# Softmax maxima moved in four copies instead of two, and the attention operands sent at other places of the DMA queue

**Trace summary.** How to read it: one execution, slowest core, us unless ns; L and a number is a source line. 1 busy time by engine, 2 the same in 40 slices (tenths; PEclk the granted TensorE clock), 3 DMA queues, 4 the chain that set the end, 5 groups by cost and what they waited for, 6 DMA issues and landing times.

```text
span 534.0 us, 10361 instructions
## 1 busy us (share of the span) xinstructions
PE 452.2 (85%) x3156; PEld 275.4 (52%) x3156; DVE 397.3 (74%) x1322; ACT 280.7 (53%) x525; POOL 237.8 (45%) x334
## 2 busy tenths in 40 slices
PE   3679668897799899998998899999999997588990
PEld 3646356676664344443432344544544453577980
DVE  4699656889765488888899789889899646445544
ACT  1656797675245344364633478668788662112330
POOL 4220015999730078786844115124066546022760
PEclk9978779999989999999998699999999988679996
DMA  8991000000000632255672003215255001112115
GB/s 348 367 367 53 1 1 1 2 2 0 1 8 0 119 103 100 79 171 147 186 175 33 3 2 89 66 32 142 73 181 198 35 20 43 27 51 72 53 45 167
DMA packets 31374, 47.58 MB, mean 89 GB/s; under 512 B 3612, under 2 KB 21340, under 8 KB 30412
## 3 DMA queue, kind: packets, MB, share of 16 engines
q1 hardware_dynamic: 29352, 43.99, 27.2%
q0 software_dynamic: 1248, 2.59, 1.5%
q10 hardware_dynamic: 720, 0.34, 0.2%
HBM read 27.59 MB, written 19.12 MB: 87 GB/s over the span
## 4 chain that ended last, share of the span: by engine, by line
PE 49%; DVE 22%; issue 11%; ACT 7%; POOL 6%; DMA 4%; SPq 1%; DVEq 0%; POOLq 0%; ACTq 0%
PE ps L1959 6%; DVE arena L1313 5%; PE ps L2065 3%; PE ps L1843 3%; PE ps L1895 3%; PE ps L1867 3%; PE ps L1897 3%; PE ps L2074 3%; PE ps L1832 3%; PE ps L1945 3%; PE ps L1670 2%; DVE st L476 2%; DVE arena L1282 2%; PE ps L1758 2%; PE ps L1940 1%
## 5 line engine op out<-in xcount | busy, mean ns | idle before, releaser
L1313 DVE CUSTOM_DVE_ANT_0 arena<-ps,const 128x512 bf16<-128x512 f32 (+3 forms) x256 | 110.5, 486 | 4.4 <-PE ps L1867 4.4
L867 ACT ACTIVATE arena<-ps 128x256 f32<-128x256 f32 (+3 forms) x128 | 85.1, 703 | 35.4 <-PE ps L1945 34.5
L609 POOL TENSOR_TENSOR arena<-arena 128x512 f32<-128x512 f32 x32 | 46.5, 1454 | 54.8 <-DVE arena L1282 54.7
L1867 PE MATMUL ps<-arena 48*128 48x128 bf16 (+3 forms) x256 | 51.2, 312 | 8.6 <-DVE arena L1313 6.9
L1959 PE MATMUL ps<-arena 128*32 128x512 f32 (+3 forms) x512 | 50.3, 458 | 0.4 <-ACT arena L867 0.4
L1945 PE MATMUL ps<-arena 51*128 51x128 bf16 (+3 forms) x256 | 48.8, 307 | 0.0
L1867 PEld LDWEIGHTS ps<-arena 48*128 48x128 bf16 x256 | 17.1, 95 | 53.4 <-DVE arena L1313 32.1
L1940 PE MATMUL ps<-bconst 64*128 64x64 bf16 x512 | 43.0, 194 | 0.1
L894 ACT ACTIVATE arena<-arena 128x512 f32<-128x512 f32 x32 | 20.2, 630 | 38.5 <-DVE arena L1282 37.6
L937 ACT ACTIVATE arena<-ps 128x512 f32<-128x512 f32 x23 | 13.7, 597 | 45.6 <-PE ps L2065 45.6
L1093 DVE SCALAR_TENSOR_TENSOR arena<-ps,mixw,arena 128x511 f32<-128x511 f32 (+2 forms) x48 | 33.2, 743 | 5.7 <-ACT arena L745 5.6
(11 more groups left out here) (268 smaller groups left out, 1085.3 us busy)
## 6 DMA issues: line engine op xcount, KB each, us to landing
slots_x<-arena SPq DMA_DIRECT2D x1, 8910.0 KB, 39.9
arena<-expert_weights SPq DMA_DIRECT2D x32, 256.0 KB, 3.6
qk_parts<-arena SPq DMA_DIRECT2D x48, 128.0 KB, 2.7
arena<-qk_parts SPq DMA_DIRECT2D x52, 96.0 KB, 2.3
arena<-moe_in SPq DMA_DIRECT2D x4, 1025.0 KB, 5.0
moe<-moe_in SPq DMA_DIRECT2D x1, 1936.0 KB, 13.7
arena<-slots_x SPq DMA_DIRECT2D x18, 66.0 KB, 1.9
arena<-qk_parts SPq DMA_DIRECT2D x4, 288.0 KB, 6.3
```

The costliest lines, as they stand in the source:

```text
L609: pool.tensor_tensor(yacc[:, ts], yacc[:, ts], pr[:, i % 2, :], ALU.add).then_inc(sem("yacc"), 1)
L867: act.activation(pt[:, u % 4, :, 0:n], ps[:, 4 + 2 * k:6 + 2 * k, 0:n], ACT.Exp, scale=ATT_SCALE).then_inc(sem("probs"), 1)
L1313: v.tensor_tensor_reduce(out=junk[:, done % 2, 0:n], in0=ps[:, k, col:col + n], in1=w["mask"][:, (3 - qt) * P:4 * P], scale=1.0, scalar=3 ...
L1867: mm = pe.matmul(ps[:, k, col:col + n], qaug[lo:lo + KR, b % 2, 2 * g + j // 2, qt * P:(qt + 1) * P], kaug[lo:lo + KR, b % 2, 2 * g + j // ...
```

**Starting point.**

| | us |
|---|---|
| median of 3 runs | 536.91 (535.93 to 540.2) |
| the profiled execution, its own time | 535.93 |
| its span in the trace | 534.0 |

**Reference program.**

```python
for e in range(E):                       # layer 0, dense over all tokens
    h = silu(xs @ w1[e].T + b1[e]); x2 = h @ w2[e].T + b2[e]; x3 = xs @ w3[e].T + b3[e]
    y = y + sum(x2 * x3 * mask_e)
...
q = rope(q); k = rope(k)                 # layer 1, 16 heads, head width 8
scores = einsum('bhqd,bhkd->bhqk', q, k) / sqrt(8); scores = where(causal, scores, -inf)
attn = softmax(scores) @ v
```

**Modification.** The order of the maxima rows goes back to head by head, so that each of the four heads of a step has its own copy of three rows (64 counts of the semaphore instead of 32). `max_parts(0)` leaves the dense loop of GpSimd, where it stood before the last addition, and becomes the first thing behind that loop. The parts of queries and keys go out at other dense steps, both tensors of a part together, and the first relayout stands after spread 23 instead of 24.

```diff
-        mres = ar.take(16).rearrange("p (q a l) -> p q a l", q=4, a=2)
-        mpc_rows = ar.take(2 * 48, BF16).rearrange("p (k q c) -> p k q c", k=2, q=4)
-        mpc = mpc_rows.rearrange("p k q (l i a) -> p k q a l i", l=2, i=3)
+        mres = ar.take(16).rearrange("p (q j) -> p q j", q=4)
+        mpc = ar.take(2 * 48, BF16).rearrange("p (k q j i) -> p k q j i", k=2, q=4, j=4)
...
-        PARTS_AFTER = {20: ((0, 0, 0),), 21: ((0, 1, 0),), 22: ((0, 0, 1), (0, 1, 1)), 23: ((0, 0, 2), (0, 1, 2)),
-                       28: ((1, 0, 0),), 30: ((1, 1, 0),), 31: ((1, 0, 1), (1, 1, 1), (1, 0, 2), (1, 1, 2))}
+        PARTS_AFTER = {18: ((0, 0),), 20: ((0, 1),), 21: ((0, 2),), 28: ((1, 0),), 30: ((1, 1),), 31: ((1, 2),)}
...
-                for n, a, part in PARTS_AFTER.get(i, ()):
-                    parts_out(sp, n, a, part)
-                if i == 24:
+                for n, part in PARTS_AFTER.get(i, ()):
+                    parts_out(sp, n, 0, part)
+                    parts_out(sp, n, 1, part)
+                if i == 23:
                     relayout(sp, "aug_first0", 0, slice(0, 2))
...
-                for hh in range(2):
-                    lo = HALF * hh + KR
-                    sp.dma_start(qaug[lo:lo + 3, b % 2, 2 * g:2 * g + 2, :], mT[6 * hh:6 * hh + 6, s % 2, :])\
+                for j in range(4):
+                    lo = HALF * (j % 2) + KR
+                    sp.dma_start(qaug[lo:lo + 3, b % 2, 2 * g + j // 2, :], mT[3 * j:3 * j + 3, s % 2, :])\
                         .then_inc(sem(f"m_rows{s % 2}"), 16)
...
             for i in range(32):
...
-                if i == DENSE - 1:
-                    max_parts(0)
...
             for it in range(-1, 15):
-                if it >= 0:
-                    max_parts(it + 1)
+                max_parts(it + 1)
...
-                            act.wait_ge(sem(f"m_rows{s % 2}"), 32 * (s // 2))
+                            act.wait_ge(sem(f"m_rows{s % 2}"), 64 * (s // 2))
...
-                                      mpc_rows[:, s % 2, qt, :], identb)
+                                      mpc[:, s % 2, qt].rearrange("p j i -> p (j i)"), identb)
...
-                    pe.wait_ge(sem(f"m_rows{s % 2}"), 32 * (s // 2 + 1))
+                    pe.wait_ge(sem(f"m_rows{s % 2}"), 64 * (s // 2 + 1))
```

More of the change, by code:

```diff
@@ L572, in last_part @@
                 pool.tensor_tensor(pc[:, a, 2, :], qk[:, a, :], pc[:, a, 1, :], ALU.subtract).then_inc(sem("parts"), 1)
[L574 to L586, removed]
             ln_rstd(pool, 2, B - 1)
@@ L620, in _, with max_parts @@
                                        ALU.mult).then_inc(sem("wog"), 1)
+            def max_parts(s):
+                k = s % 2
+                pool.wait_ge(sem("mx"), 16 * (s + 1))
+                pool.tensor_copy(mpc[:, k, :, :, 0], mx[:, k]).then_inc(sem("m_parts"), 1)
+                pool.wait_ge(sem("m_parts"), 4 * s + 1)
+                pool.tensor_tensor(mres[:, :, :], mx[:, k], mpc[:, k, :, :, 0], ALU.subtract).then_inc(sem("m_parts"), 1)
+                pool.wait_ge(sem("m_parts"), 4 * s + 2)
+                pool.tensor_copy(mpc[:, k, :, :, 1], mres[:, :, :]).then_inc(sem("m_parts"), 1)
+                pool.wait_ge(sem("m_parts"), 4 * s + 3)
+                pool.tensor_tensor(mpc[:, k, :, :, 2], mres[:, :, :], mpc[:, k, :, :, 1], ALU.subtract)\
+                    .then_inc(sem("m_parts"), 1)
             def router_input(b, step):
```

**Outcome.** Slower: a run takes 1.0% more time than it did.

The changed kernel takes 542.46 us (median of 12 runs, 539.13 to 545.82), the kernel before 537.0 us beside it (12 runs): ratio 1.0102, 95% interval 1.0073 to 1.0132, or 5.5 us more. The profiled execution after took 539.82 us with a span of 538.0 us, some 2.6 us under its own median. So the two traces differ by 4.0 us, less than the medians; the point "Trace and medians" further down shows where.

What follows compares the result with a forecast made beforehand. TensorE was taken to bound the dense stage, with VectorE close behind, and attention too, the in-order SyncE queue taking part in both. 536.9 + 2.5 + 2 + 0.6 = 542.0 us, range 537 to 547.

Steps and rivals of the forecast that it cites:

- a spread held in an in-order queue: Dense stage, SyncE queue: spread 19 starts at about 232.7 instead of before 229.97, lands at 236.3; VectorE stalls 2.6 us.
- The dense term: Dense stage: the late spread 19 stalls VectorE, which feeds TensorE; taken as +2.5 us.
- some tenths for spread 22: Dense stage: spread 22, behind the last parts, may add some tenths of a microsecond.
- The hand-over: Hand-over to attention: GpSimd's last addition before the first maxima and four issues, 1.3 + 1.5 us later; 2 us stays.
- The step on the short steps of attention: Steady attention: four issues and landing end half a microsecond late; longer steps hide it, +0.6 us over few short steps.
- The earlier relayout saves nothing: Dense stage: moving the relayout earlier gains no time, since no wait for it shows.

**Why the prediction was right, and which terms were off.**

- **Forecast and result.** The forecast was 542.0 us from 536.9 us, by three terms: 2.5 us in the dense stage, 2 us at the hand-over to attention, 0.6 us in the steps of attention. Measured were 542.46 us against 537.0 us. The stretches of the trace give 3.15, 1.59 and 1.04 us for the three, together 5.8 us. Two terms were too small and one too large, and the third arose at another place than forecast. So the way and the main mechanism were right, but that the total came within half a microsecond is in part luck; the interval of the ratio alone is 1.6 us wide to each side.

- **Main cause: a spread held in an in-order queue.** The forecast said that the expert weights of step 19 (spread 19) would start only behind the first six part writes, at about 232.7, land at 236.3 and stall VectorE by 2.6 us. The spread started at 232.90, and VectorE's multiplication began at 237.46 after 3.73 us of waiting, where it had begun at 233.71. This made 3.15 us of the loss. With the same parts sent one place later, behind spread 19, the loss of the dense stage went away wholly (49.79 us from step 17 to step 31, against 49.80 before and 52.95 after the change). With nothing but the places of the parts and the relayout changed, the dense stage was 3.7 us longer and the kernel took 1.0088 of the time of before. The Trainium skill, "DMA: Bandwidth & Descriptors", section "Anatomy of one DMA — SWDGE (gpsimd) path", says that a wait on a semaphore happens on the sequencer that issues the DMA, before it is dispatched. The queue here is that of SyncE, and the trace agrees: after spread 18 nothing left the queue for 8.7 us, though spread 19 needs nothing of the parts and left by 224.18 where it stood ahead of them.

- **The dense term was mis-sized: the landing took longer.** The forecast took the median of 3.6 us from issue to landing. The two spreads that left together behind the six writes landed after 4.5 and 5.1 us. With the late start of 0.2 us this put VectorE's multiplication 3.8 us behind its place instead of 2.6 us. VectorE then took back 0.66 us up to the next one (4.50 us between the two before the change, 3.84 us after), and 3.15 us were left. Why the landing took longer was not shown by a run of its own: in the kernel with the parts behind spread 19 the spread that followed the same six writes left alone and landed in 3.8 us, and spread 19 before the change in 3.3 us. The forecast also named some tenths for spread 22 and then did not add them to its 2.6 us; the 1.40 us that VectorE waited for that spread did not reach TensorE.

- **The half clock cost nothing here.** TensorE's stop of 2.25 us put step 19 2.41 us late. Then the granted clock was 0.50 and 0.65 in the next 4 us (1.2 GHz for a part of it, 1.00 before the change), and step 19 to step 20 took 4.25 us instead of 3.06 us. That looks like a second cost, but the next step was set by VectorE: its layer norm of that stretch ended as long after its multiplication as at full clock (5.47 us to the products of step 21 in both). And with only the parts and the relayout moved, TensorE stood still for 2.81 us, kept the full clock of 2.4 GHz, and the dense stage lost more, 3.7 us. The Trainium skill, "TensorE: Matmul & The Clock Gate", section "What's actually happening", has the throttled state as the default and activity as what releases it. The order seen in the changed kernel, idle, then half clock, then full, agrees; the longer stop shows that one of this length does not always bring the half clock.

- **The hand-over was mis-sized the other way.** The forecast summed 1.3 us for max_parts behind GpSimd's last addition and 1.5 us for two more issues, and kept 2 of the 2.8 without a reason of its own. The first is right in kind and measured 1.08 us (8.30 against 7.22 us to the first transpose of maxima). With four copies alone the second measured 1.10 us, as an issue of three rows takes 0.64 us by the median, a little less than the 0.72 us of one of six, and the product follows the end of the last issue by 1.1 us and not by 1.4 us. Together they cost 1.59 us: with both, ScalarE's copy came 0.43 us after the first transpose, not 1.07 us, since the activation ahead of it was already over (it ended at 291.12, ahead of the transpose at 291.46).

- **The step on the short steps of attention missed.** The forecast had copies of short steps land half a microsecond late everywhere. Nothing was lost there: steps 2 to 8 took 57.69 us against 57.70, steps 10 to 15 42.68 us both times. The forecast had priced four issues and the landing at about 4.5 us, and did not count the steps that its 0.6 us stood for; in the same step of the changed kernel the product came 3.92 us after the first issue (333.74 to 337.66), where two issues had needed 3.85 us (329.18 to 333.03). The 1.04 us were lost around steps 8 and 9, where the queue also carries six part writes and four relayout copies per step. That the size is near the forecast 0.6 us is luck. The timeline of the queue before:

```profile
367.73 1.56 SPq L438 DMA_DIRECT2D arena<-arena  x2
369.33 3.79 SPq L368 DMA_DIRECT2D qk_parts<-arena  x6
...
374.89 0.57 ACT L952 ACTIVATE arena<-ps 12x512 bf16<-12x512 bf16 x1
375.49 1.56 SPq L438 DMA_DIRECT2D arena<-arena  x2
```

  and after, with TensorE's waits for the rows:

```profile
369.82 3.05 SPq L378 DMA_DIRECT2D arena<-qk_parts  x4
371.69 0.57 ACT L947 ACTIVATE arena<-ps 12x512 bf16<-12x512 bf16 x1
372.97 2.86 SPq L437 DMA_DIRECT2D arena<-arena  x4
...
376.96 0.11 PEld L1935 LDWEIGHTS ps<-bconst 64*128 64x128 bf16 x4 [0.74 <-DMA arena<-arena]
...
379.79 3.05 SPq L378 DMA_DIRECT2D arena<-qk_parts  x4
380.11 0.57 ACT L947 ACTIVATE arena<-ps 12x512 bf16<-12x512 bf16 x1
383.22 2.85 SPq L437 DMA_DIRECT2D arena<-arena  x4
...
387.18 0.11 PEld L1935 LDWEIGHTS ps<-bconst 64*128 64x128 bf16 x4 [0.29 <-DMA arena<-arena]
```

  Before, the copies left as soon as ScalarE was done (375.46, issue 375.49). After, the rows of step 8 were ready at 372.26 and left at 372.97, those of step 9 at 380.68 and left at 383.22: the queue had not caught up. 1.3 us more per step is nothing in a queue with gaps, and late copies in a queue without.

- **"The earlier relayout saves nothing" held.** With only the parts and the relayout moved, all later stretches are as before to 0.01 us.

- **Trace and medians.** Up to the rows of step 15 the traced execution after is 5.59 us late (433.01 against 427.42), and at the end only 4.0 us. The last stage, from those rows to the end of the span, took 105.0 us there and 106.6 us before. In the other traces it took 106.2 to 106.5 us, and 104.3 us with the parts put back, though its code is the same in all. The granted clock of this stage differs from one execution to the next, 0.73 from 445 to 470 us before and 0.80 from 450.6 to 475.6 us after. So the short last stage is no gain of the change; how much of it the clock makes is not shown. The median, 5.5 us, is near the 5.8 us of the stretches; 0.12 us of these came back between the first masked product and step 2.

- **What stays open.** The times of the partial kernels do not add up exactly: the parts alone measured 0.88% and the rest alone 0.63%, together more than the 1.02% of the whole. Their intervals, about 0.3% each way, allow it. The shares above rest on the stretches of single traces, not on the times. What the later max_parts(0) costs in time is seen only as a difference: the changed kernel with the parts put back, at 1.0063, is the one with four copies alone, at 1.0019, with the later max_parts(0) added, and their intervals overlap. Also open is why TensorE stayed at half clock longer behind the hand-over in two of the six traces, and whether this alone makes the 1.2 us that they lost there.

**What to carry to other kernels.**

In an in-order DMA queue, place a transfer that waits for a slow producer behind every transfer that the coming steps need, not at the place where its data might be ready: here one place too early cost the dense stage over 3 us, and one place later nothing. A few more issues in a queue cost only where the queue has no gap or where an engine already waits at its end; look for the stretch in which it carries the most. When half clock shows behind a wait of TensorE, look for the engine that sets the start of the next steps before you count it as a loss: here that was VectorE, and the half clock cost nothing.

**What the runs showed of the hardware.**

- A copy of three rows of 1 KB within SBUF takes 0.64 us of the queue to issue (median), one of six rows 0.72 us: halving a small copy saves a tenth of its issue, so two for one nearly doubles the time. To issue a spread of 256 KB takes 0.32 us.
- After 2.25 us without a product TensorE was granted half clock for the next pair of products (2.07 us instead of 1.02 us), and about 3 us passed until the full clock was back. After 2.81 us without a product, in the kernel with only the parts and the relayout moved, the clock stayed at full (pairs of 1.12 and 1.02 us).
- Two spreads of 256 KB that left together behind six writes of 128 KB landed 4.5 and 5.1 us after their issue; one that left alone behind such writes landed after 3.8 us, the median before the change was 3.6 us.
- Where the granted clock is the same, stretches of a step schedule repeat to 0.01 us between executions and between kernels (57.69 to 57.70 us for six steps in six traces), while whole times spread by 1%. Where the half clock lasted longer, a stretch grew from 17.6 to 18.7 us. Where parts of a change cost a microsecond, the stretches tell what the times cannot, once the clock beside them is compared.
